# A fused cross-attention kernel: rows of wv and of the second residual centred in advance, the last row tile in two column halves, and the output rows of batch 1 scaled by GpSimd and finished by VectorE

**Profile.** The page is one execution under the profiler, slowest core; times in us unless marked ns, Lnnn a source line. Parts: engine busy times, 40 slices in busy tenths (PEclk is TensorE's granted clock), DMA queues, the critical chain, the costliest instruction groups (busy, mean ns, idle before and its releaser), DMA issues.

```text
span 131.6 us, 1619 instructions; the slowest of 8 cores (129.7 to 131.6 us)
## 1 busy us (share of the span) xinstructions
PE 118.4 (90%) x550; PEld 98.6 (75%) x550; DVE 92.8 (70%) x160; ACT 73.8 (56%) x140; POOL 58.9 (45%) x56
## 2 busy tenths in 40 slices
PE   6819999999999999999999999999999999999200
PEld 6717888888888788888889888888888888888100
DVE  0239868999999999992856722899952792238881
ACT  4054625998798799905259951690083704508710
POOL 2000000030868231699940335969449103942980
PEclk9999999999999999999999999999999999999975
DMA  3899999206999360001500000000002200030034
GB/s 110 128 377 361 280 319 334 87 0 211 357 177 291 57 271 5 0 0 19 220 0 0 5 0 0 0 0 2 0 5 80 80 0 0 20 139 0 34 126 159
DMA packets 5911, 14.00 MB, mean 106 GB/s; under 512 B 784, under 2 KB 1552, under 8 KB 5520
## 3 DMA queue, kind: packets, MB, share of 16 engines
q1 hardware_dynamic: 5904, 13.91, 34.0%
HBM read 11.81 MB, written 2.10 MB: 106 GB/s over the span
## 4 chain that ended last, share of the span: by engine, by line
PE 82%; DMA 5%; POOL 4%; ACT 3%; DVE 1%; POOLq 1%; issue 0%; DVEq 0%; SPq 0%
PE bank L236 57%; PE bank L258 16%; DMA xT_in<-in_x_cols 5%; PE bank L326 3%; PE bank L291 2%; POOL y_rstd L922 2%; POOL xT_in L928 2%; PE bank L299 1%; ACT k_squares L496 1%; PE bank L278 1%; POOLq L45 1%; PE bank L274 1%; PE bank L275 1%; DVE xT_in L713 1%; ACT xT_hi L430 0%; ACT wt_hi L437 0%
## 5 line engine op out<-in xcount | busy, mean ns | idle before, releaser
L886 POOL TENSOR_TENSOR q_squares<-q_squares 128x512 f32<-128x512 f32 x3 | 4.7, 1577 | 29.7 <-ACT q_squares L447 29.7
L466 ACT ACTIVATE probs<-bank,s_bias 128x512 f32<-128x512 f32 x8 | 5.5, 687 | 17.4 <-DVE s_bias L663 17.4
L236 PE MATMUL bank<-pT_hi,c_hi 128*128 128x512 f32 x36 | 14.4, 401 | 0.0
L236 PE MATMUL bank<-pT_hi,c_lo 128*128 128x512 f32 x36 | 14.1, 391 | 0.0
L236 PE MATMUL bank<-pT_lo,c_hi 128*128 128x512 f32 x36 | 14.0, 390 | 0.0
L236 PE MATMUL bank<-kT_hi,qT_hi 128*128 128x512 f32 x32 | 12.6, 395 | 0.0
L236 PE MATMUL bank<-kT_hi,qT_lo 128*128 128x512 f32 x32 | 12.5, 390 | 0.0
L236 PE MATMUL bank<-kT_lo,qT_hi 128*128 128x512 f32 x32 | 12.5, 390 | 0.0
L896 POOL TENSOR_TENSOR c_lo<-c_in,c_hi 128x384 fp32r<-128x384 f32 x8 | 10.1, 1286 | 1.3 <-ACT c_hi L430 1.3
L886 POOL TENSOR_TENSOR k_squares<-k_squares 128x512 f32<-128x512 f32 x3 | 3.9, 1299 | 13.1 <-ACT k_squares L447 13.1
L661 DVE TENSOR_REDUCE s_max<-bank 128x1 f32<-128x512 f32 x8 | 5.5, 686 | 5.9 <-PE bank L236 5.9
(11 more groups left out here) (136 smaller groups left out, 335.9 us busy)
## 6 DMA issues: line engine op xcount, KB each, us to landing
c_in<-in_ctx_rows SPq DMA_DIRECT2D x2, 768.0 KB, 6.6
q_raw<-in_w_text SPq DMA_DIRECT2D x4, 256.0 KB, 6.9
xT_in<-in_x_cols SPq DMA_DIRECT2D x4, 256.0 KB, 7.1
probs<-in_w_out SPq DMA_DIRECT2D x4, 256.0 KB, 9.2
xT_in<-in_x_cols SPq DMA_DIRECT2D x1, 1024.0 KB, 9.1
y<-in_x_rows SPq DMA_DIRECT2D x1, 1024.0 KB, 9.3
xT_in<-in_x_rows SPq DMA_DIRECT2D x1, 1024.0 KB, 5.0
out_rows<-y SPq DMA_DIRECT2D x4, 256.0 KB, 2.5
```

Source lines behind the costliest of these rows:

```text
L236: last = nc.tensor.matmul(psum, l, r, start=(k == 0 and n == 0), stop=(k == chunks - 1 and n == 2))
L466: nc.scalar.activation(probs[:, t, :], S[t][:, :], ACT.Exp, scale=SCALE, bias=s_bias[:, t:t + 1], accum_out=p_sum[:, t:t + 1]).then_inc(s_ ...
L886: nc.gpsimd.tensor_tensor(side.squares[:, 0, :], side.squares[:, 0, :], side.squares[:, c, :], ALU.add).then_inc(side.added, 1)
```

**Old kernel.**

| | before |
|---|---|
| time, median of 3 runs | 135.56 us (135.16 to 135.8) |
| span of the profiled execution, slowest core | 131.6 us (cores: 129.7 to 131.6) |
| TensorE busy | 118.4 us (90%) |
| VectorE busy | 92.8 us (70%) |
| ScalarE busy | 73.8 us (56%) |
| GpSimd busy | 58.9 us (45%) |
| TensorE in the chain that ended last | 82% of the span |
| granted TensorE clock, mean of the dies | 0.974 and 0.970 |

**Reference program.**

```python
text_p  = H_l @ W_text + b_text            # H_l = x
audio_p = H_a @ W_audio + b_audio          # H_a = ctx
Q = layer_norm(text_p, g1, beta1)
K = layer_norm(audio_p, g2, beta2)
V = audio_p
alpha = softmax(Q @ K.T / sqrt(512))
H_hyper = (alpha @ V) @ W_out + b_out
return layer_norm(H_hyper + H_l, g_out, beta_out)
```

**Modification.** The mean of each row of `wv` is taken off before it is used: ScalarE's cut also sums the row, the sums become negative means, and the cut is made a second time with the mean as bias. VectorE's low part takes the mean as a scalar. The rows of the second residual are summed, and centred, by ScalarE. The output rows of batch 1 therefore have a mean of zero, and no mean is taken in the end. The last row tile is multiplied as two halves of 256 columns, in two banks. GpSimd multiplies tiles 0 to 2 by `g_out`, VectorE the two halves of the last tile, and VectorE finishes every tile (times the inverse deviation, plus `beta_out`). The store of the last half is issued by ScalarE's queue. The diff, cut to its core:

```diff
@@ ScalarE: centring wv @@
             for i in range(KD):
                 act.wait_ge(s_wvmm, i + 1)
-                cut(wv_hi[:, i, :], S[i][:, :], s_wvhi)
+                nc.scalar.activation(wv_hi[:, i, :], S[i][:, :], ACT.Copy,
+                                     accum_out=wv_sum[:, i:i + 1]).then_inc(s_wvsum, 1)
             act.wait_ge(s_resparts, KH)
             cut(res_parts_hi, res_parts[:, :], s_resphi)
+            act.wait_ge(s_wvsum, KD)
+            nc.scalar.activation(wv_mean[:, :], wv_sum[:, :], ACT.Copy, scale=-1.0 / H).then_inc(s_wvmean, 1)
+            act.wait_ge(s_wvmean, 1)
+            for i in range(KD):
+                nc.scalar.activation(wv_hi[:, i, :], S[i][:, :], ACT.Identity,
+                                     bias=wv_mean[:, i:i + 1]).then_inc(s_wvhi, 1)
             for c in range(KH):
                 normed_hi(audio, 0, c)
@@ VectorE: low part of wv @@
-                    rest(wv_lo[:, c, :], S[c][:, :], wv_hi[:, c, :], s_wvhi, c + 1, s_wvlo)
+                    wv_rest(c)
@@ TensorE: the last tile @@
-            output(1, 3)
+            pe.wait_ge(s_y, done(0, T, T - 1))
+            pe.wait_ge(s_plo, done(1, T, T - 1))
+            for half, psum in ((LEFT, R[3]), (RIGHT, S[3])):
+                rows = slice((T - 1) * P, T * P)
+                for k in range(KD):
+                    for n, (l, r) in enumerate(three(pcT_hi[:, k, rows], pcT_lo[:, k, rows], wv_hi[:, k, half],
+                                                     wv_lo[:, k, half])):
+                        last = nc.tensor.matmul(psum[:, 0:H // 2], l, r, start=(k == 0 and n == 0),
+                                                stop=(k == KD - 1 and n == 2))
+                last.then_inc(s_omm_last, 1)
@@ ScalarE: second residual and squares of batch 1 @@
+            def residual_sum1(t):
+                act.wait_ge(s_xres, done(1, T, t))
+                nc.scalar.activation(y_squares[:, t, :], y_of[1][:, t, :], ACT.Copy,
+                                     accum_out=y_sum[:, t:t + 1]).then_inc(s_ysum1, 1)
+            def centre_residual1(t):
+                act.wait_ge(s_ymean1, 1)
+                nc.scalar.activation(y_of[1][:, t, :], y_of[1][:, t, :], ACT.Identity,
+                                     bias=y_minus_mean[:, t:t + 1]).then_inc(s_xcent, 1)
             def sum_squares1(t):
                 act.wait_ge(s_y, done(1, T, t))
-                nc.scalar.activation(y_minus_mean[:, t:t + 1], y_sum[:, t:t + 1], ACT.Copy,
-                                     scale=-1.0 / H).then_inc(s_ymean1, 1)
-                act.wait_ge(s_ymean1, t + 1)
-                nc.scalar.activation(y_squares[:, t, :], y_of[1][:, t, :], ACT.Square, bias=y_minus_mean[:, t:t + 1],
+                nc.scalar.activation(y_squares[:, t, :], y_of[1][:, t, :], ACT.Square,
                                      accum_out=y_ssq[:, t:t + 1]).then_inc(s_yssq1, 1)
...
-            def times_rstd1(t):
...
+            def sum_squares_last(n, half):
+                t = T - 1
+                act.wait_ge(s_y_last, n + 1)
+                nc.scalar.activation(y_squares[:, t, half], y_of[1][:, t, half], ACT.Square,
+                                     accum_out=y_ssq[:, t + n:t + n + 1]).then_inc(s_yssq_last, 1)
+                act.wait_ge(s_yssq_last, n + 1)
+                if n == 0:
+                    nc.scalar.activation(y_var_half[:, :], y_ssq[:, t:t + 1], ACT.Identity, scale=1.0 / H,
+                                         bias=consts[:, EPSILON, 0:1]).then_inc(s_yvar_half, 1)
+                else:
+                    act.wait_ge(s_yvar_half, 1)
+                    nc.scalar.activation(y_var[:, t:t + 1], y_ssq[:, t + 1:t + 2], ACT.Identity, scale=1.0 / H,
+                                         bias=y_var_half[:, 0:1]).then_inc(s_yvar_last, 1)
@@ ScalarE: order of batch 1 @@
             exps(1, 3)
+            residual_sum1(0)
+            residual_sum1(1)
             for j in range(T):
                 probs_hi(1, j)
+            residual_sum1(2)
+            residual_sum1(3)
+            minus_means1()
             probs_ctx_hi(1, 0)
             norm_y0(2)
             probs_ctx_hi(1, 1)
             norm_y0(3)
+            centre_residual1(0)
             probs_ctx_hi(1, 2)
-            sum_squares1(0)
-            sum_squares1(1)
-            times_rstd1(0)
-            sum_squares1(2)
-            times_rstd1(1)
-            times_rstd1(2)
+            for t in range(1, T):
+                centre_residual1(t)
+            for t in range(T - 1):
+                sum_squares1(t)
+            sum_squares_last(0, LEFT)
+            sum_squares_last(1, RIGHT)
+            act.wait_ge(s_yout_last, 2)
+            act.dma_start(out[1, :, (T - 1) * H + H // 2:T * H], y_of[1][:, T - 1, RIGHT]).then_inc(s_stored, DMA)
@@ VectorE: rows of batch 1 @@
+            def output_rows_last(n, half, psum):
+                t, y = T - 1, y_of[1]
+                dve.wait_ge(s_xcent, T)
+                dve.wait_ge(s_omm_last, n + 1)
+                nc.vector.scalar_tensor_tensor(out=y[:, t, half], in0=psum[:, 0:H // 2], scalar=p_inv[:, 1, t:t + 1],
+                                               in1=y[:, t, half], op0=ALU.mult, op1=ALU.add).then_inc(s_y_last, 1)
+            def scale_last(n, half):
+                dve.wait_ge(s_y_last, n + 1)
+                nc.vector.tensor_tensor(y_scaled[:, T - 1, half], y_of[1][:, T - 1, half], go_row[:, half],
+                                        ALU.mult).then_inc(s_yg_last, 1)
+            def finish1(t, columns, made):
+                nc.vector.scalar_tensor_tensor(out=y_of[1][:, t, columns], in0=y_scaled[:, t, columns],
+                                               scalar=y_rstd[:, t:t + 1], in1=be_row[:, columns], op0=ALU.mult,
+                                               op1=ALU.add).then_inc(made, 1)
...
-            output_rows_and_sum1(0)
-            output_rows_and_sum1(1)
-            centre_scale1_of_sum(0)
-            output_rows_and_sum1(2)
-            centre_scale1_of_sum(1)
-            output_rows(1, 3)
-            centre_scale1_of_sum(2)
-            row_stats(1, 3)
-            var_last()
-            centre_scale_last()
-            half_y, half_be = y_of[1][:, T - 2, H // 2:H], be_row[:, H // 2:H]
-            dve.wait_ge(s_ycgr, T - 1)
-            nc.vector.tensor_tensor(half_y, half_y, half_be, ALU.add).then_inc(s_yout1_half, 1)
+            output_rows(1, 0)
+            output_rows(1, 1)
+            output_rows(1, 2)
+            finish1_whole(0)
+            output_rows_last(0, LEFT, R[3])
+            scale_last(0, LEFT)
+            output_rows_last(1, RIGHT, S[3])
+            scale_last(1, RIGHT)
+            finish1_whole(1)
+            finish1_whole(2)
+            dve.wait_ge(s_yg_last, 2)
             dve.wait_ge(s_yrs_last, 1)
...
+            finish1(T - 1, LEFT, s_yout_last)
+            finish1(T - 1, RIGHT, s_yout_last)
@@ GpSimd @@
-            def shift1(t, columns=slice(0, H)):
...
+            def scale1(t):
+                pool.wait_ge(s_y, done(1, T, t))
+                nc.gpsimd.tensor_tensor(y_scaled[:, t, :], y_of[1][:, t, :], go_row[:, :], ALU.mult).then_inc(s_yg1, 1)
...
+            scale1(0)
             rstd1(0)
+            scale1(1)
             rstd1(1)
-            shift1(0)
             rstd1(2)
-            shift1(1)
-            shift1(2, slice(0, H // 2))
-            rstd1(3)
+            scale1(2)
+            rstd1(T - 1)
```

More of the change, by code:

```diff
@@ L35, in cross_attention @@
     WARM_UP = 11
+    LEFT, RIGHT = slice(0, H // 2), slice(H // 2, H)
     def done(b, per_batch, i):
@@ L69, in cross_attention @@
         w_mean = sb("w_mean", [P, KD + KH])
+        wv_sum, wv_mean = sb("wv_sum", [P, KD]), sb("wv_mean", [P, KD])
         xT_in, cT_in = sb("xT_in", [P, KH, L]), sb("cT_in", [P, KD, L])
@@ L90, in cross_attention @@
         y_bias = sb("y_bias", [P, T])
-        y_sum, y_minus_mean, y_ssq = sb("y_sum", [P, T]), sb("y_minus_mean", [P, T]), sb("y_ssq", [P, T])
+        y_sum, y_minus_mean, y_ssq = sb("y_sum", [P, T]), sb("y_minus_mean", [P, T]), sb("y_ssq", [P, T + 1])
+        y_var_half = sb("y_var_half", [P, 1])
         wt_in, wa_in = q_raw, k_raw[:, 0:KD, :]
@@ L99, in cross_attention @@
         y_squares = k_squares
+        y_scaled = probs
         pcT_hi, pcT_lo = cT_hi, cT_lo
@@ L125, in cross_attention @@
         s_wvmm, s_wvhi, s_wvlo = sem("wv_product"), sem("wv_hi_made"), sem("wv_lo_made")
+        s_wvsum, s_wvmean = sem("wv_row_sums"), sem("wv_row_means")
         s_resparts, s_resmm, s_res = sem("res_parts_made"), sem("res_product"), sem("res_row_made")
@@ L162, in cross_attention @@
         s_yvar0, s_yrs0, s_ybias = sem("y0_var_made"), sem("y0_rstd_made"), sem("y0_bias_made")
[L163 to L166, removed]
+        s_xcent = sem("residual1_centred")
+        s_ysum1, s_ymean1, s_yssq1, s_yvar1, s_yrs1 = (
```

(69 more changed lines are left out.)

**Estimate beforehand.** TensorE, almost without a gap until 122.7 us, then a tail of rows work and stores, was taken to bound the kernel: 135.56 - 1.65 + 0.1 + 1.6 = 135.6 us, shaded to 135.4, range 134.2 to 136.6.

**Effect.** Change in run time: +0.86%.

The changed kernel is slower: 136.25 us (median of 7 runs, 135.29 to 136.97) against 135.16 us (134.64 to 137.45) for the kernel before in the same comparison. The ratio is 1.0086, 95% interval [1.0051, 1.0121], so the loss is 0.7 to 1.6 us.

What follows compares the result with a forecast made beforehand.

Steps and rivals of the forecast that it cites:

- A stall of 1.6 us in the middle: Mean and centring passes before first kT_hi delay GpSimd's squares 1.95 us; TensorE's spread, waiting for the power, stalls 1.3-1.9 us.
- such a gain: GpSimd's adds and subtractions may run faster without colliding with VectorE's; with this the 135.6 us sum was shaded to 135.4.
- its way to the slower side: Sum of squares stalls too, by VectorE's add colliding with GpSimd: delay 2.2 us, tail saves only 1.2, kernel 136.6 us.
- A tail 1.65 us shorter: Behind TensorE's last product: row means already gone, left half about 1 us early, halves end near 127.15 instead of 128.82.
- The split costs TensorE about 0.1 us: Last row tile multiplied as two halves: TensorE loses about 0.1 us; no other slowing of its products is in the sum.
- The stores behind the tail as before: Stores behind VectorE's last finish: the forecast's sum has no term for any change there.
- The passes over the second residual: ScalarE's passes over the second residual lie in its idle time and cost nothing.

**Why the prediction was wrong.**

The prediction was 135.4 us, a shade faster than before. The kernel became slower, by a ratio of 1.0086 [1.0051, 1.0121], although 136.25 us lies inside the range of 134.2 to 136.6. The main cause of the loss is the centring of wv on ScalarE. It delays the first kT_hi (the high part of the normalised keys, which ScalarE cuts) by 1.82 us, TensorE then stands still for VectorE's last add of squares, and its spread of the second batch's inverse deviation (four small products in the middle of the span, "the spread" below) comes 1.21 us later on every core. Without this centring the changed kernel took 0.9996 [0.9958, 1.0035] of the time before; with this centring alone the kernel before took 1.0084 [1.0040, 1.0127].

The prediction had this loss, and had it even larger. The steps that failed are two terms of its sum, put at 0.1 us and at nothing: TensorE's products behind the spread (measured +0.53 us) and the stores behind VectorE's last finish, the last operation on the output rows (measured +0.80 us).

- *A stall of 1.6 us in the middle, handed on from ScalarE to GpSimd, whose power -0.5 TensorE's spread takes.* Right at its source, too large, and TensorE stopped elsewhere. The squares of the second text batch did reach GpSimd, which adds them, 1.78 us later (1.95 was expected). But its add took 1.30 us there instead of 1.72. The prediction used such a gain only to shade the total. VectorE subtracted with two operands in SBUF beside that add in both kernels; before, one such subtraction had begun 0.11 us ahead of it, after, 0.53 us ahead. That this timing decides is my reading and was not tested. So the power came 1.36 us later. TensorE did not stop for it: into the spread it stepped by 0.227 us on all cores, as before. It stopped for VectorE's last add of squares, for 0.87 us, which the prediction named only as its way to the slower side. The two ways nearly tie. By an estimate from these traces, the power alone would have cost about 1.2 us as well: it came 1.36 us later and had 0.18 us to spare (0.24 us from its end to the spread, where 0.055 is what a spread took that did wait for it).
- *A tail 1.65 us shorter.* Right in size: from the last product to the last finish 6.10 us became 4.28, 1.82 us less on all cores. This reordering is the gain that the change has. The chain was another in its last part, so that the size is partly luck. Expected were the last power 3.1 us behind the last product and the end of the two halves 1.25 us behind the power. Measured were 2.6 and 1.7 us, since the halves stand behind the finishes of two whole tiles in VectorE's queue.
- *The split costs TensorE about 0.1 us, and nothing else slows it.* The first part holds in the layout of before: with the two new three-column tiles declared behind the large ones, 18 products of 256 columns took 0.10 us more than nine of 512. In the layout of the change they cost nothing (0.114 us a step, against 0.227). The missing term is the other one. Each product on wv stepped at 0.233 us instead of 0.227, and TensorE lost 0.53 us between the spread and its last product. Declaring the two tiles behind the large ones brought 0.227 back and 0.40 us with it. The prediction had no term for what a small tile's declaration does to those behind it.
- *The stores behind the tail as before.* This was assumed without being said, and it was wrong. From the last finish to the end the cores took 3.09 us on average before and 3.89 after. Stores of tile 1, tile 2 and two halves now come within about 1.5 us. Putting the last store back on the sync engine's queue left the stretch at 3.76 us; leaving out one store of 256 KB made it 3.53, where five kernels with the new tail and every store showed 3.66 to 3.95. Crowding is likely and not shown, and the cause stays open; a single profile has cores from 2.6 to 3.8 us even before.
- *Sum.* Measured stretches: +1.21 in the middle, +0.53 on TensorE, -1.82 in the tail, +0.80 behind the last finish, together +0.7 us; the prediction had +1.6, +0.1, -1.65 and 0, together about 0. The timed difference is 0.7 to 1.6 us, so the measured stretches explain its lower edge. The stretch from the start to VectorE's first norm was 1.2 us longer in the changed kernel's profile, at a granted clock of 0.92 over the first 45 us instead of 0.98; part of the timed difference may come from there. With only the last store put back on the sync engine's queue, and a clock of 0.97 there, the kernel took 1.0053 [1.0011, 1.0096] of the time before, 0.7 us.

The passes over the second residual were rightly taken as free. With the two small tiles declared behind the large ones and those passes in place, TensorE's stretch behind the spread was 60.17 us against 60.04 before, and the halves account for 0.10 of the 0.13.

**What to carry to other kernels.**

Where one engine runs without a gap and others hand it results just in time, work moved into an earlier stage to relieve the tail costs most of its delay there (1.21 of 1.82 us here); look for the engine with idle time at that place, not in the whole span. Follow each queue in its program order, since an instruction that stands behind an unrelated one inherits its wait: moving one add here cost 3.6 us in one stretch. When several ways end close together, read from the start-to-start times of the waiting engine which of them stops it. And when a change adds small tiles ahead of the large ones, compare the step of the products before and after, and try them behind.

**What the runs showed of the hardware.**

- The step of TensorE's products depended on where the tiles lie against each other: 0.227 us and 0.233 us for the same 128x512 product at a granted clock of 1.00 (2.4 GHz), changed by the declaration of two tiles of three columns. The products of the audio projection, of which one operand had moved too, went from 0.2275 to 0.229 us. The products of the scores, whose two operands had moved together, have nearly the same mean duration in both kernels (390 to 395 ns before, 390 to 396 after). The best layout was not the same for both shapes: products of 256 columns took 0.114 us in one and 0.119 in the other.
- An add of VectorE with two tiles in SBUF took 1.50 us beside GpSimd's subtractions and 0.68 us alone; VectorE's operations with one operand in a bank kept their 0.75 us beside a busy GpSimd. GpSimd suffers too: 1.72 us instead of 1.30 for the same add. The Trainium skill, "GPSIMD Engine Reference", section "1. Specifications", says that GpSimd shares its SBUF interfaces with VectorE, with contention when VectorE has two SBUF inputs. The traces agree, with the numbers just given.
- The stretch behind the last finish differs by core within one execution, for the same instructions: 2.6 to 3.8 us before, 3.6 to 4.4 after. With one store left out, four cores took 3.05 to 3.30 us and four 3.66 to 4.13, and neighbours (0 and 1, 2 and 3, and so on) agreed to 0.2 us.
